# Weight and table preparation taken out of its own block and woven into the network's written order

## The chip, the cores and the metric

The kernel runs on one core of a Trainium2 chip. The metric is device time in microseconds (us) of one execution. Times before are the median of three runs.

## The reference, cut to what matters

The input is x, 128 images of 64 x 256 numbers. Four layers follow, each of the form x = x + FFN(condition(x)):

```python
x = x + ffn0(warp(x, shift, angle))            # bilinear warp; ternary-weight FFN with GELU
x = x + moe(masked_attention_pool(x, kind))    # 4 experts, top 2 of 4, GELU
x = x + freq(adapter(x, language))             # low-rank adapter + layernorm; FFT -> matrix -> inverse FFT
x = x + ffn3(x @ W[category] + b[category])    # ternary-weight FFN, silu(gate) * up

def weight_quant(w):                           # the ternary weights of ffn0 and ffn3: 5 matrices of 256 x 1024
    scale = 1.0 / clip(mean(abs(w)), 1e-5)
    return clip(round(w * scale), -1, 1) / scale
```

Three things depend on weights alone: the five ternary matrices; one 256 x 256 matrix that stands for FFT, frequency weight and inverse FFT together; and a constant row for each expert (c_sum - c[e] + b2). The warp's positions depend on shift and angle alone.

## The kernel before, in words

**Two blocks.** The first (`prep`, L283 to L516) runs to its end on every engine before the second (`network`, from L519) begins. In `prep`, ScalarE queues the loads of all tables (L356 to L367, the largest is moe_w2 with 4 MB); VectorE works out the warp's positions (L422 to L489); SyncE stores them to HBM (L344 to L348). Then come: an identity in f16 (L493); GELU of an expert bias spread into columns (L373, L496, L498); on TensorE the frequency matrix in two steps (L390, L404) and the experts' constant rows (64 matmuls at L396, 2 at L398, 8 at L411), with copies by ScalarE (L376) and VectorE (L500, L502, L505). Last, VectorE quantises the five matrices one after the other: sum of absolute values (L510), total over partitions by TensorE (L416), scale (L512, L513), and three passes over 128 x 2048 (L514 to L516). The raw matrices go through two tiles, so the third load waits until the first matrix is quantised (L350).

**The network** treats four images at a time (32 sets). Each engine has threads, one for each stage, written as generators; a `yield` ends a step. One string per engine (`ORDER`, L109) says which thread does its next step, and the engine runs its steps in exactly that order: a step that waits holds all that stand behind it.

```python
def weave(eng, **threads):
    live = {name[0]: thread for name, thread in threads.items()}
    for thread in live.values():
        next(thread)
    for name in ORDER[eng]:
        next(live[name], None)
```

The letters on VectorE are: c coordinates of a set (L812), w warp (32 steps a set: 16 x 8 products at L836, sums at L840 to L851), f front (ffn0), a attention and router, p plan of a block of sets for the experts, e eviction of an expert tile, r, b and l the last two layers. On GpSimd: g one window gather (L1172, 16 a set), s scatter to the experts' list (L1192), y fetch of expert outputs (L1206), f and b small roots. On SyncE: g, x, m, r loads and regrouping of a set, z the zero-fill of the experts' lists in HBM (L717; 17 MB from a zeroed tile), w and l expert weights and rows, c, b, o, s the rest. On TensorE: f, a, e, b, l.

When the network begins, VectorE sets the mask and a weight tile to fixed values (L1147, L1148); then SyncE's first load (L649) goes out; gathers, hats on ScalarE (L1256) and products follow. The first front needs its set's four images warped and regrouped (L682, tile c). The ternary matrices are read by TensorE at L1428 and L1434, the first of them by the first front.

Of the kernel before, what the change touches and what calls it, by code (L numbers as in the profile page):

```python
# [21 lines left out]
P = 128  # L22
# [33 lines left out]
UNITS = NU * GT  # L56
VIRT = 2 * EXP
# [31 lines left out]
class Chain:  # L89
# [10 lines left out]
    def spaced(self, ins):  # L100
# [10 lines left out]
        "ccwwwwwwwwwwwwwwwwwwwwwwwwwwwwwwwwwwwwcfwfwfwffwfwwfwwfwfwfwwffwfwwfwwfwfwffwfwwwwwwwwfwwwwcfafafwffwwaaafwfawaw"  # L111
        "awfafwfawawaafffwwawfawawawfafafwawawaaaffrwwwwfwwwwwwawawfwfwafwafawcfwafawawafawawaaawawafafafawawaffwafpawpap"
        "wpfpwpwpfpfpfpwpwwpffpwpwpwpwwwfwwwwwwcwwwafaffffwawawfawwwwfwwaaafafwfffawawaawwfwwaafaaaawefawfaffafaawwwwwwfw"
        "wwwwcwwweaawfwafafaffwwwwwafawawawafawaaweawawawafafafwaaawaapfffpwpwpwpfpwpwpwepfpfpfwpwpwpffpwpwwcewwffwwfwfwf"
        "fwawawwefwwaaafwwfwfwffefawawafawaaaawfawawawawfafafwawawaffaawwwwwwcfwwbebfrfffwfawafwwfawawawbfwfwfwaffwawfawa"
        "fawaweaaawbabaawfafaffawafawaawbwbfwwwwwwwwcwbeawawbbwafawafwfwffwlawalafawawawaafwawawawawawawlfeafwaffafwaapfp"
        "wpwpfpwepwpfpfpfpwpwpwpwpffpwpwewcffwfwfwwffwwawefawlfwrwabawawfwfwfffwwabawfawawwfawawaaawfawfawfawawalffawawea"
        "waafwwcfwfwfwlffwafawwfwalawawlbwfwfwfweafffawawfawawfafafawwwffawawawawawalwabafawaawbelwwwwlalfaflwflfbfcwwwfa"
        "wawfalwfwfwfweffwwfawfalawfafwafwawaafwwwafawawawawabawabawaarwfwwewwwcwlafafwfwwafafwawwlwlbfwalawaeafawawaawfw"
        "afwaffafwawawafawbeafawaapfpwpfwpffpfpwpwepwplpwpwpwpwpwpwpwewfwfwwfwfwffwcafawlwfwalawafwfwfffwawfawawawawwfawa"  # L120
        "aawawfawfafawalweffawawalaabwfbbwwwfwflfwfwwfwfawalflwalwalawbefwfcfffawawawfalawfawaalwfafawfawawwawffawawawawa"
        "awfwlewlblwlabarwwwcwawawwalwfbfbfabffabalawaleafaalblwfawawawawawawfawfafffalaawbwwwwwfelwflwlwflflfwwffwwwwwlw"
        "fwcwwwwfwfwfwalaelflfwlabawabwrwwwalafawafawalaalwlblbfbfwbaffafwabawweafawalabafaapwpfpwplpfwplplfplpwpwpwpwpff"
        "pwplpwwewfwlwfwwfwlfwlflfwlawafwcwfawawelawfbfwbfffarlawlalwlfawawefawwbfbfabfawbbffwwwelwwbawafawawlawlawlawlla"
        "wafaafwfwwfwlfwwcfwwwfawawwlflbelblfarfaffwawwfwwwwlafawbababfbfbfawffawaawwwlwlblwlweafawawlawawafawafafwwaalfl"
        "fclwlwfwwfwlawafwefwfffwlawafawwwwwwlaflawlalafafafaawwbffbwreawawawawafawlawawawaawcwbwwlblalblabfwfwbfwfafweaw"
        "awwwlbwfawawlalalflawawaawwwlwwalawawafafafweaffwafawaapwpwplplplplpbpfpbpwprpfpfwpfwpwpwlwwffwwbwlelblflbfbfwfc"
        "blffwwwwwlflwlblfawawwlwfwwelfawfaffwawwwfwwwlflawlawblebfrfafffawawawaawlwwwwwblblelblabafbawawawlafawafafwaafw"
        "elblfflwlwfawlawcwwwlfwfawfaffwawwfwwwlflwlaflfawfffebabawrawawaaclfwawwaflafalblalbafbafbafwawlbaawwwwlflelflww"
        "bfwlfwaffafwwwwwwlafawafwwfwlfwlfwlwlawawaffeababawaaarawawawafacawalawwaawwlblblwlbfbabafwfwffwlwwweawawalblwlw"  # L130
        "lwfawwafalawawawaaalawawawawafawafwalaapleplfplpffwpfpbpbpwprpfpwpwplpwpwwpflfwlfwlwlwffwbwbeblbbwwcffwfwlfwlblf"
        "lfwwwwwlfwwwflwwfeafwafffwwwfwwfwcawawbablrlflwwleafwfffawawawawawlaawfaaaaaaaelalflalfaafwfwbfwblbfbwbfawalwelf"
        "lwlfwwfffwwblfwweafawalwwwwfwfwfwlaflflawlacawbabafraawwawawlawawawawawaalaalellfwfwflffababwbwbwbawawlflalflwwl"
        "bfwfwfaffwawaflawawefawaawwlflalaflafwawabafbafarawaawcwwwlfwwwwwwlwlfelalafwfwbafbafbabwlbwwwafawlalalflawwabaa"
        "wlfwfwfffwwwealafawawawafawawalaaplplplpfpwpfwpbpfbpffprpwpwwplpwepfpfwfwlfwlflfwlwcwwwlbwbfbwbbfwwlwlwwelflfwff"
        "fwblfwwfwlwfwfwfwffwwwwwwwlfblblfrlefwfwfwcwwlwwwwwwlwlwlalawwwebawbawbablbwwwwlwlwlwelblwwwwwwwlwwewwwwlwlwlwla"
        "webawbarawlawawaawwlwlalawlabawbabawbwlbwaffawawaalflellfbfffflfflffflfflllbbfrffffleaalllalaabablbaababaaaallll"
        "eblaaaaaaaaaaalffllllfaafbfbfffraaalebablbalblblafaaaaaflbaaaaaaaaalaaelplflpfpfpppppppppplpppfflffffffllllffbeb"
        "frfffflllllfbbblbbfelblflflflfflfllllebbrlllellbbbbblaalblllelaaalelalalalaaaaalllblblrelllblblbbblbleaaaaaalala"
        "lalaabbrllalallbbbblbeaaallblllaaaaaaaalaaaaaaaaapaappplplplplpppppppppebblrllllbbbblbellllbllllllelleblbllrlbbb"  # L140
        "eblblllblellllllllblblrelllblblbbblblellllbbrlllllebblbbbllllbllellllbbrelllllbbblebbllllbelllllllllblblrlllblbl"
        "bblblbllllbblllllbblbbbllllbllllllllllllllllll",
    "gpsimd":
# [139 lines left out]
def prep(nc, t, g):  # L283
# [8 lines left out]
    with ExitStack() as ctx:  # L292
# [47 lines left out]
        def _(sp):  # L340
            for i, name in enumerate(BITW):
# [7 lines left out]
                if i >= 2:  # L349
                    sp.wait_ge(s_q, i - 1)  # L350
# [1391 lines left out]
```

## Time and profile before

| what | us |
|---|---|
| median of 3 runs (lowest, highest) | 2682.69 (2677.75, 2686.18) |
| the profiled execution's own time | 2682.12 |
| its span, first to last instruction | 2680.2 |
| TensorE busy | 2109.7 (79%) |
| VectorE busy | 1800.7 (67%) |
| ScalarE busy | 1626.1 (61%) |
| GpSimd busy | 987.5 (37%) |

### The profile page before, as it was taken

The page shows a single profiled execution, that of the slowest core. Times are in us where ns is not written, and L with a number is a line of the kernel's source. Part 1 is how long each engine was busy: PE and PEld are TensorE (multiplying, and loading weights), DVE is VectorE, ACT ScalarE, POOL GpSimd, SP SyncE. Part 2 cuts the span into 40 slices and gives each one's busy share as a digit, 9 for nine tenths or more (in the row PEclk, how much of TensorE's full clock was granted, in tenths as well). Part 3 has the DMA queues.
Part 4 walks back from the last instruction along what each step waited for, and adds up shares of the span by engine and source line. Part 5 has one row for each costly group of instructions (what it writes and reads, how often), then busy time and mean ns, then how long its engine had stood idle before and what let it go on. Part 6 is the DMA issues. An engine that isn't in the chain of part 4 may idle for free. (4 is left out here: it accounts for less than half of the span.)

```text
span 2680.2 us, 50696 instructions
## 1 busy us (share of the span) xinstructions
PE 2109.7 (79%) x12000; PEld 1623.6 (61%) x12000; DVE 1800.7 (67%) x7954; ACT 1626.1 (61%) x2787; POOL 987.5 (37%) x1092
## 2 busy tenths in 40 slices
PE   4004488787888888889888988888889999999975
PEld 2002267566666666667666666666667787777753
DVE  3457778677777778788887877777776554443444
ACT  0004356556756766668777766777767776657552
POOL 0034544544544444444544444444442220211110
PEclk9555589899988999999999999999999999999976
DMA  4552334444344455554544544454455446436432
GB/s 156 200 178 65 97 114 131 122 139 131 108 142 130 118 147 144 158 157 144 157 144 145 162 139 140 145 153 132 146 162 183 147 123 191 138 125 197 139 108 55
DMA packets 291314, 375.93 MB, mean 140 GB/s; under 512 B 127138, under 2 KB 234055, under 8 KB 276044
## 3 DMA queue, kind: packets, MB, share of 16 engines
q1 hardware_dynamic: 260016, 297.02, 36.8%
q0 software_dynamic: 28672, 68.21, 8.9%
q10 hardware_dynamic: 2332, 7.47, 0.7%
q8 instruction: 100, 1.64, 0.3%
q14 instruction: 194, 1.59, 0.2%
HBM read 291.23 MB, written 72.93 MB: 136 GB/s over the span
## 5 line engine op out<-in xcount | busy, mean ns | idle before, releaser
L1172 POOL DMA_INDIRECT w_win<-in_windows,w_idx x512 | 523.5, 1023 | 866.6 <-DMA w_win<-in_windows,w_idx 621.2
L836 DVE TENSOR_TENSOR w_prod<-w_win,w_hat 128x36 f32<-128x36 f32 x4096 | 536.3, 221 | 331.2 <-issue 328.6
L1547 PE MATMUL bank<-moe_w,moe_hidden_T 128*128 x2528 | 643.5, 396 | 28.9 <-DVE moe_y L1043 24.1
L1531 PE MATMUL bank<-moe_xT,moe_w_tile 128*128 128x256 f32 (+1 forms) x3008 | 651.6, 362 | 11.1 <-ACT moe_xT L1331 5.8
L1531 PEld LDWEIGHTS bank<-moe_xT,moe_w_tile 128*128 128x128 f32 x3008 | 524.4, 199 | 87.7 <-issue 13.5
L1547 PEld LDWEIGHTS bank<-moe_w,moe_hidden_T 128*128 128x128 f32 x2528 | 473.5, 197 | 107.8 <-issue 48.1
L1348 ACT ACTIVATE moe_hidden_T<-bank,moe_b 128x256 f32<-128x256 f32 (+1 forms) x752 | 286.9, 436 | 195.9 <-PE bank L1531 155.8
L1206 POOL DMA_INDIRECT moe_y_back<-moe_out_sorted,rows_back x128 | 127.6, 997 | 287.1 <-DMA moe_y_back<-moe_out_sorted,rows_back 148.0
L1348 ACT ACT_TABLE_LOAD x139 | 178.3, 1283 | 70.7 <-PE bank L1531 50.7
L1192 POOL DMA_INDIRECT moe_in_sorted<-c,rows x128 | 134.0, 1047 | 227.4 <-DMA moe_in_sorted<-c,rows 87.9
L1129 DVE SCALAR_TENSOR_TENSOR hidden_back<-bank,back_stats,hidden_back 128x512 f32<-128x512 f32 x128 | 95.4, 745 | 126.0 <-ACT hidden_back L1388 116.9
L1388 ACT ACT_TABLE_LOAD x115 | 147.5, 1283 | 2.4
L1428 PE MATMUL bank<-L_w_ternary,q1T_front 128*128 128x512 fp8e4 x256 | 86.4, 423 | 53.3 <-DVE hidden_front L884 48.9
L1416 PE MATMUL bank<-ident_f,q_front 128*128 128x128 f16 x128 | 14.3, 242 | 136.6 <-DVE q_front L871 136.1
L1256 ACT ACTIVATE w_hat<-w_t 128x512 f32<-128x512 f32 x64 | 40.4, 632 | 127.5 <-DVE w_out L851 110.5
L1428 PE MATMUL bank<-L_gate_ternary,q1T_back 128*128 128x512 fp8e4 x256 | 85.6, 419 | 38.2 <-DVE hidden_back L1129 33.4
L884 DVE SCALAR_TENSOR_TENSOR hidden_front<-bank,front_stats,L_b_rows 128x512 f32<-128x512 f32 x128 | 95.2, 744 | 20.8 <-PE bank L1428 13.6
L1388 ACT ACTIVATE hidden_back<-bank,back_stats 128x512 f32<-128x512 f32 x128 | 88.0, 687 | 31.0 <-PE bank L1428 27.7
L1318 ACT ACTIVATE q_front<-hidden_front,half_magic,front_tile_stats 128x1024 f16<-128x1024 f32 x64 | 79.6, 1243 | 43.4 <-DVE front_tile_stats L890 37.3
L1318 ACT ACTIVATE q_back<-hidden_back,half_magic,back_tile_stats 128x1024 f16<-128x1024 f32 x64 | 79.3, 1240 | 39.0 <-DVE back_tile_stats L1136 33.5
L1274 ACT ACTIVATE hidden_front<-hidden_front 128x1024 f32<-128x1024 f32 x64 | 67.7, 1059 | 55.1 <-DVE hidden_front L884 47.9
L1416 PEld LDWEIGHTS bank<-ident_f,q_front 128*128 128x128 f16 x128 | 9.5, 107 | 147.1 <-DVE q_front L871 143.3
(260 smaller groups left out, 3840.6 us busy)
## 6 DMA issues: line engine op xcount, KB each, us to landing
moe_w_tile<-in_moe_w SPq DMA_DIRECT2D x94, 1024.0 KB
L_cond_W<-in_L_cond_W SPq DMA_DIRECT2D x128, 256.0 KB
adapters<-in_adapter SPq DMA_DIRECT2D x128, 192.5 KB
gamma_beta<-in_gamma_beta SPq DMA_DIRECT2D x128, 128.0 KB
moe_x<-moe_in_sorted SPq DMA_DIRECT2D x64, 256.0 KB
moe_out_sorted<-moe_y SPq DMA_DIRECT2D x64, 256.0 KB
x_front<-in_x SPq DMA_DIRECT2D x32, 256.0 KB
w_win<-in_windows,w_idx POOLq DMA_INDIRECT x512
```

The source lines that it names most:

```text
L836: ins = v.tensor_tensor(out3, win, hy, ALU.mult)
L884: v.scalar_tensor_tensor(HBA[:, n * 512:(n + 1) * 512], A0[:, :], sa[:, DQ][:, one(u)], b1B[:, n * 512:(n + 1) * 512], ALU.mult, ALU.add). ...
L1129: v.scalar_tensor_tensor(hb, B1[:, :], sbk[:, DQ][:, one(u)], hb, ALU.mult, ALU.mult).then_inc(E["b_hb"], 1)
L1172: gp.indirect_dma_start(out=V[:, g_ * WLEN:(g_ + 1) * WLEN], out_offset=None, in_=t["windows"], in_offset=bass.IndirectOffsetOnAxis(ap=idx ...
L1192: gp.indirect_dma_start(out=XS, out_offset=bass.IndirectOffsetOnAxis(ap=pos[par][:, c:c + 1], axis=0), in_=C1[:, u * D:(u + 1) * D], in_of ...
L1206: gp.indirect_dma_start(out=YG[:, c * D:(c + 1) * D], out_offset=None, in_=YS, in_offset=bass.IndirectOffsetOnAxis(ap=posb[:, c:c + 1], ax ...
L1318: return s.activation(to[:, :], hidden[:, :], ACT.Identity, bias=hmag[:, :], scale=scale)
L1348: ins = s.activation(hT[:, (f % (2 * FPU)) * TILE:(f % (2 * FPU)) * TILE + width(n)], (H0, H1)[r % 2][:, (f % FPU) * TILE:(f % FPU) * TILE ...
L1388: s.activation(HBB[:, n * 512:(n + 1) * 512], B0[:, :], ACT.Silu, scale=sbk[:, 6 * TT + u:6 * TT + u + 1]).then_inc(E["b_silu"], 1)
L1428: last = te.matmul(bank[:, :], q1t[:, d * QT + u * P:d * QT + (u + 1) * P], w[:, d * F + n * 512:d * F + (n + 1) * 512], start=(d == 0), s ...
L1531: last = te.matmul((H0, H1)[r % 2][:, (f % FPU) * TILE:(f % FPU) * TILE + width(n)], W1[n % 3][:, d * F + f * P:d * F + (f + 1) * P], XT[: ...
L1547: last = te.matmul(Y[:, u * D:(u + 1) * D], hT[:, (f % (2 * FPU)) * TILE + u * P:(f % (2 * FPU)) * TILE + (u + 1) * P], ap(moe2, weight + ...
```

## The change

`prep` becomes `prepare` and keeps only the table loads, the first two raw loads, and the warp's positions with their stores. All other work of it becomes one more thread, `init`, with the letter i: 37 steps on VectorE, 10 on TensorE, 3 on ScalarE, 3 on SyncE (raw loads three to five). Each engine waits for the table loads (`s_ld`) at the network's start. Users wait: the first front for two quantised matrices (`i_q` >= 2), and everything whose tiles share memory with the preparation's (expert rows and weights, `XB`, adapters, category weights) for `i_end`, which VectorE gives after its last step. Banks change: the totals go to B2, the constant rows through B1, H0 and H1. All order strings are new, for the whole network.

```diff
+NLD = 16 * (13 + 4)
 ORDER = {
     "vector":
-        "ccwwwwwwwwwwwwwwwwwwwwwwwwwwwwwwwwwwwwcfwfwfwffwfwwfwwfwfwfwwffwfwwfwwfwfwffwfwwwwwwwwfwwwwcfafafwffwwaaafwfawaw"
+        "ciiiciiiiwiiwwiwiwiwiwwiwwwiwwiwiwiwiwiiwwiwiwiwwwwwwiwiwiwwiwwiwciwififwfwffwwwwwiwwifwiwfwwifiwfwfffwwfwwwwfww"
     "gpsimd":
-        "gggggggggggggggggggggggfggggggfggggfggggggfgggggfggggfgsgsgsggsggggfggggfggsggsfgsgsggggggfgggggfggggfgsggsgsgsg"
+        "gggggggggggggggggggggggggggfggggggfggggggfggggfgggggggfgggggfggsgsfgsggsggfggggggfgsgsggsgfgsgggfgggggfgggggggfg"
     "tensor":
-        "fffffffffaaaffaaffaaafffffaaafafaafafafffffaaeaefefefaeafeaeeeaeafefefeefefeaeeeaeaeeeefaefaeefaeaefaeeeeeeefeef"
+        "iiiiiiiifififffffffaaafffaafaafaffffaaaffffaaaafaffffaafafffeeeafefaefaeaefeeaeeefeefefefaeefaeaeeefefeeeefaeaef"
     "sync":
-        "xxggmzzzzcrrgrrgrrgrrogbbmxrrgorrgbmxrrgwwlwrroglmrrlwxgyorlwrgymlwrrxygwlyrrlwgyowlyrmwrylgxrlwrgoymlwrrxygwlob"
+        "ggxxmzzzizirrigrrgrrcrrgobbrrmgxrrgobrrmgxrrgowwwllrrgmxwlrrgyowlrrygwlmyrroxgwlylrrygmwlwyxwrrlygowrrlgmyxwlrry"
...
         @block.sync
-            for i, name in enumerate(BITW):
...
+            for i in range(2):
+                sp.dma_start(raw[i][:, :], t[BITW[i]]).then_inc(s_raw[i], 16)
+            sp.wait_ge(s_geo, 1)
+            sp.dma_start(frD, fr[:, :]).then_inc(s_out, 16)
...
             sp.wait_ge(s_out, 64)
...
+            def init(_):                                      # SyncE
+                for i in range(2, len(BITW)):
+                    yield
+                    sp.wait_ge(E["i_q"], i - 1)
+                    sp.dma_start(raw[i % 2][:, :], t[BITW[i]]).then_inc(s_raw[i], 16)
...
+            def init(_):                                      # VectorE
+                yield
+                v.tensor_copy(idb[:, :], ident).then_inc(E["i_id"], 1)
+                yield
+                v.memset(gb5[:, :], 0.0).then_inc(E["i_set"], 1)
...
+                for i, name in enumerate(BITW):
+                    r = raw[i % 2]
+                    yield
+                    dve.wait_ge(s_raw[i], 16)
+                    v.tensor_reduce(wsum[:, i:i + 1], r[:, :], AX.X, ALU.add, apply_absolute_value=True).then_inc(E["i_sum"], 1)
+                    yield
+                    dve.wait_ge(E["i_tot"], i + 1)
+                    yield from ch.spaced(v.tensor_scalar(wmean[:, i:i + 1], B2[:, 4 * i:4 * i + 1], 1.0 / (D * F), 1e-5, ALU.mult, ALU.max))
...
+                    v.tensor_scalar(wq[name][:, :], r[:, :], 1.0, None, ALU.min, saturate=False).then_inc(E["i_q"], 1)
+                yield
+                dve.wait_ge(E["i_k5"], 1)
+                v.tensor_copy(K5[0:5, :], B1[0:5, 0:D]).then_inc(E["i_k5c"], 1)
+                yield
+                dve.wait_ge(E["i_fm"], 1)
+                yield from ch.spaced(v.tensor_copy(freqM[:, :], Y[:, :]))
+                yield
+                dve.wait_ge(E["i_kb"], 1)
...
+                dve.wait_ge(E["i_q"], len(BITW))
+                dve.sem_inc(E["i_end"], 1)
...
+            def init(_):                                      # TensorE
+                for ri, terms in enumerate((((0, 0), (1, 1)), ((1, 0), (0, 2)))):
+                    yield
...
+                for i in range(len(BITW)):
+                    yield
+                    pe.wait_ge(E["i_sum"], i + 1)
+                    te.matmul(B2[:, 4 * i:4 * i + 1], ones[:, :], wsum[:, i:i + 1], start=True, stop=True).then_inc(E["i_tot"], 1)
+                yield
+                pe.wait_ge(E["i_gbc"], 1)
+                for i in range(EXP * NFB):
+                    te.matmul(B1[0:5, 0:D], gb5[:, 5 * i:5 * i + 5], moe2[:, i * D:(i + 1) * D], start=(i == 0), stop=False)
...
+                pe.wait_ge(E["i_fac"], 2)
...
+                last.then_inc(E["i_fm"], 1)
+                yield
+                pe.wait_ge(E["i_k5c"], 1)
...
+                last.then_inc(E["i_kb"], 1)
```

Counted in the strings:

| where | before | after |
|---|---|---|
| warp steps ahead of the first plan step, VectorE | 113 | 126 |
| warp steps ahead of the first eviction, VectorE | 152 | 163 |
| front, attention steps ahead of the first expert step, TensorE | 27, 18 | 31, 19 |
| l, b, e steps left after the last warp step, VectorE | 230, 105, 27 | 189, 88, 23 |
| expert, l, b steps left after the last front step, TensorE | 173, 120, 50 | 110, 86, 35 |
| y steps left after the last gather, GpSimd | 52 | 40 |

## Rows read from the trace of the kernel before

**Rows 1.** The page's 40 slices of 67 us: TensorE's granted clock in tenths.

```profile
PEclk9555589899988999999999999999999999999976
```

**Rows 2.** Windows: length, busy us of each engine (instructions), clock, DMA share, GB/s.

```profile
97.00:135.00 38.00, 0.00 (x0) 0.00 (x0) 5.09 (x11) 4.89 (x9) 6.13 (x6) 0.50 0.72 282
...
345.00:1000.00 655.00, 539.98 (x2927) 424.12 (x2925) 489.45 (x2501) 403.61 (x753) 314.60 (x346) 0.93 0.44 128
1000.00:2000.00 1000.00, 863.54 (x5085) 671.49 (x5084) 787.86 (x3636) 721.85 (x1222) 459.02 (x503) 0.95 0.51 148
2000.00:2600.00 600.00, 559.15 (x3387) 443.91 (x3386) 292.39 (x878) 399.50 (x649) 111.49 (x130) 0.97 0.50 154
```

**Rows 3.** Timeline around the block's end: start, us, engine, what, idle before.

```profile
29.57 0.44 SPq L348 DMA_DIRECT2D w_offsets_all<-w_offsets  x1
...
95.26 1.23 DVE L516 TENSOR_SCALAR L_down_ternary<-raw 128x2048 fp8e4<-128x2048 f32 x1
...
97.11 0.27 DVE L1147 MEMSET mask<- 128x258 f32 x1 [0.62 <-PEq L292]
...
99.55 0.64 SPq L649 DMA_DIRECT2D w_frac<-w_frac_all  x1
```

**Rows 4.** DMA issues before 260 us: count, KB each, median us to landing.

```profile
moe_out_sorted<-moe_w_tile SPq DMA_DIRECT2D x8, 1024.0 KB, 16.7
...
raw<-in_L_gate SPq DMA_DIRECT2D x1, 1024.0 KB, 4.8
...
w_offsets_all<-w_offsets SPq DMA_DIRECT2D x1, 16.0 KB, 1.9
```

**Rows 5.** Groups by line before 160 us: busy us, mean ns, idle before.

```profile
L396 PE MATMUL bank<-moe_w,gelu_b_columns 128*5 128x256 f32 x64 | 14.0, 379 | 0.0
L510 DVE TENSOR_REDUCE weight_sums<-raw 128x1 f32<-128x2048 f32 x5 | 11.4, 2281 | 0.0
...
L514 DVE TENSOR_SCALAR raw<-raw,weight_scales 128x2048 f32<-128x2048 f32 x5 | 6.4, 1286 | 0.2
...
L404 PE MATMUL bank<-dft,freq_A 128*128 128x256 f32 x16 | 3.7, 386 | 0.0
...
L505 DVE COPY moe_offset_rows<-bank 128x512 f32<-128x512 f32 x2 | 1.4, 692 | 1.8 <-PE bank L411 1.7
...
L513 DVE RECIPROCAL weight_scales<-weight_means 128x1 f32<-128x1 f32 x5 | 0.8, 164 | 0.2
```

**Rows 6.** Timeline of the network's first two sets on VectorE and TensorE.

```profile
134.56 3.87 DVE L836 TENSOR_TENSOR w_prod<-w_win,w_hat 128x36 f32<-128x36 f32 x32 [21.47 <-issue]
...
157.05 0.87 DVE L836 TENSOR_TENSOR w_prod<-w_win,w_hat 128x36 f32<-128x36 f32 x6 [17.43 <-issue]
...
164.40 0.61 DVE L851 TENSOR_TENSOR w_out<-w_cols 128x256 f32<-128x256 f32 x1
...
168.55 4.22 DVE L836 TENSOR_TENSOR w_prod<-w_win,w_hat 128x36 f32<-128x36 f32 x32 [3.54 <-issue]
...
178.65 4.22 DVE L836 TENSOR_TENSOR w_prod<-w_win,w_hat 128x36 f32<-128x36 f32 x32 [4.69 <-issue]
...
185.66 0.61 DVE L851 TENSOR_TENSOR w_out<-w_cols 128x256 f32<-128x256 f32 x1
...
198.99 0.61 PE L1416 MATMUL bank<-ident_f,q_front 128*128 128x128 f16 x4 [106.74 <-DVE q_front L871]
...
202.18 0.75 DVE L884 SCALAR_TENSOR_TENSOR hidden_front<-bank,front_stats,L_b_rows 128x512 f32<-128x512 f32 x1
```

**Rows 7.** L390's matmuls before 34.5 us, and after 34.7: ns min/median/max.

```profile
L390 PE MATMUL bank<-dft,freq_w x12: 601/631/792, 29.3 to 34.1; 128*128 128x256 f32 x12
...
L390 PE MATMUL bank<-dft,freq_w x21: 379/379/601, 34.1 to 38.7; 128*128 128x256 f32 x21
```

**Rows 8.** Timeline: TensorE's first instruction for the experts.

```profile
335.46 0.90 PE L1516 MATMUL bank<-const,moe_x 128*128 128x128 f32 x3 [0.54 <-DMA moe_x<-moe_in_sorted]
```

**Rows 9.** The page's group of the fetches of expert outputs on GpSimd.

```profile
L1206 POOL DMA_INDIRECT moe_y_back<-moe_out_sorted,rows_back x128 | 127.6, 997 | 287.1 <-DMA moe_y_back<-moe_out_sorted,rows_back 148.0
```

More of the change, by code:

```diff
@@ L115 @@
[L115 to L124, printed above, removed]
@@ L552, in network @@
         XA = [sb(f"x_front{i}", TT * D) for i in range(2)]
-        XB = [sb(f"x_back{i}", TT * D) for i in range(2)]
         C0 = sb("c0", TT * D)
@@ L577, in network, with sb1 @@
         plan = sb("plan", 4 * GT, I32)
-        W1 = [sb(f"moe_w1_tile{i}", NDB * F) for i in range(3)]
+        A2h = sb("adapter_hidden_T", QT)
+        bn = sb("bn_stats", TT * 6)
+        mv = sb("mean_var", TT * 4)
+        sbk = sb("back_stats", 32)
+        sv = sb("back_tile_stats", 8)
+        W1 = [sb("moe_w1_tile0", NDB * F)]
+        first = ExitStack()
+        def sb1(name, cols, dt=F32):
+            return first.enter_context(nc.sbuf_tensor(name, [P, cols], dt))
+        raw = [sb1(f"raw{i}", 2 * F) for i in range(2)]
+        dft = sb1("dft", 5 * NDB * D)
+        wf = sb1("freq_w", 2 * NDB * D)
+        fA = sb1("freq_A", 2 * NDB * D)
+        gb = sb1("gelu_b1", EXP * NFB)
+        gb5 = sb1("gelu_b1_columns", EXP * NFB * 5)
+        b2e = sb1("moe_b2", D)
+        sel = sb1("sum_column", 5)
+        K5 = sb1("moe_offsets", D)
+        pick = sb1("offset_picks", EXP * P)
+        wsum = sb1("weight_sums", len(BITW))
+        wscale = sb1("weight_scales", len(BITW))
+        prepare(nc, t, {**g, **locals()})
+        first.close()
+        W1 += [sb(f"moe_w1_tile{i}", NDB * F) for i in (1, 2)]
+        XB = [sb(f"x_back{i}", TT * D) for i in range(2)]
         XL = sb("moe_x", TILE // P * D)
@@ L792, in _ @@
                   weights=each(weights_in, range(GT)), y_out=each(moe_out, range(GT)), back=each(back_in, q_),
-                  cond=each(last_in, q_), store=each(store, q_))
+                  cond=each(last_in, q_), store=each(store, q_), init=each(init, range(1)))
             for par in range(2):
@@ L1152, in _ @@
                   last=each(last, q_), plan=each(make_plan, range(NBK)), experts=each(evict, range(GT)),
-                  warp=each(warp, q_), coords=each(coords, q_))
+                  warp=each(warp, q_), coords=each(coords, q_), init=each(init, range(1)))
         @block.gpsimd
@@ L1406, in _ @@
             weave("scalar", front=each(front, q_), attend=each(attend, q_), back=each(back, q_), last=each(last, q_),
-                  experts=each(experts, range(UNITS)), hats=each(hats, q_))
+                  experts=each(experts, range(UNITS)), hats=each(hats, q_), init=each(init, range(1)))
         @block.tensor
@@ L1648, in _ @@
+            pe.wait_ge(s_ld, NLD)
             q_ = range(NQ)
             weave("tensor", front=each(front, q_), attend=each(attend, q_), back=each(back, q_), last=each(last_part, q_),
-                  experts=each(experts, range(UNITS)))
+                  experts=each(experts, range(UNITS)), init=each(init, range(1)))
 def kernel(**inputs):
```

335 lines of the change are left out of this document (158 added, 177 removed).

## Prediction

> **What bounds the kernel now.** I read the windows first. From 345 us to 2000 TensorE is busy 82 to 86% of the time and VectorE 75 to 79%; from 2000 to 2600 TensorE is busy 93% and VectorE 49% [rows 2]. So TensorE sets the pace from the first expert tile on, with VectorE close behind until the warps are done. Before that TensorE does little: its first instruction for the experts is at 335.46 [rows 8], and its granted clock is at half in the slices up to there [rows 1]. The start is serial. The last quantising pass ends at 95.26 + 1.23 = 96.5 us, and the network's first instruction runs at 97.11 [rows 3]. In the 38 us that follow VectorE is busy for 5.1 us [rows 2]: its warp steps wait for gathers, which crawl beside the zero-fill (21.47 us of idle before the first products, 17.43 before the next) [rows 6]. The chain of waits reaches back only to the last fifth of the span, so I argue from stages: the start is a delay in front of all, and the question is how much of it the change removes and what then stands in its place.
>
> **What the change removes at the start.** The tables' last store goes out at 29.57 [rows 3] and lands 1.9 us later [rows 4]: 31.5. With the same 0.62 us of change of block and the same 97.11 to 99.55 = 2.44 us of fills [rows 3], SyncE's first load goes out at 31.5 + 0.6 + 2.4 = 34.5 rather than at 99.55: 65.0 us earlier. That is the most that the start can give; gathers, zero-fill and hats follow with it, since nothing of theirs needs the moved work.
>
> **What it adds on VectorE.** One matrix costs 2.28 (sum), 1.29, 1.23 and 1.23 (three passes; L515 is like L516) and two short ones of 0.16: 6.35 us [rows 3, 5]; five make 31.8, beside some 4 us of copies. VectorE runs its string in order, so what counts is the place of each step.
> - Seven i steps stand ahead of the first warp step: columns, sum and two of the passes of the first matrix, some 6.5 us. They fall into the 21.47 us in which it waited for gathers: nothing. Six more (6.35 us) stand ahead of the second image's products and fall into the 17.43: nothing. If that cover were gone they would cost 12.8.
> - Five (1.23 + 2.28 + 0.16 + 0.16 + 1.29 = 5.1) stand among the second image's steps, where VectorE has no idle time: 5.1 us. The first pair of images, out at 165.0 [rows 6], loses that.
> - Ten steps stand among the next pair's: 1.2 ahead of it, 5.1 within its first image and 4.9 within its second: 11.2 us. VectorE was idle for 3.54 and 4.69 us there [rows 6], partly to read offsets into registers, which stays. What is absorbed lies between 0 and 8.2; I take about half, 3.9: a loss of 7.3.
>
> So the second pair, out at 186.27 [rows 6], comes 65.0 - 5.1 - 7.3 = 52.6 us earlier, at 133.7. Four last steps of the fifth matrix (3.9 us) then stand ahead of the first front's scaled input: its transposes (198.99) [rows 6] can be ready 48.7 us earlier, at 150.3. Between these and the first half's eviction (202.18) [rows 6] the new string puts seven warp steps for one, and two copies of at most 0.69 [rows 5]. One warp step takes (185.66 - 164.40) / 16 = 1.33 us [rows 6]; 6 x 1.33 + 1.4 = 9.4 us. The first front's matrices are thus served about 39 us earlier than before. That is a delay of f only: later strings mix both kinds alike.
>
> **What it adds on TensorE.** The first two groups run at once (33 us on), when nothing else is there. But all five totals and the 64 matmuls of the constant rows stand ahead of the first front's transposes. The fifth sum ends some 2.4 us before the second pair, at 131.3, so the 64 run from 131.9. They took 14.0 us [rows 5]; before them TensorE has been idle but for totals, so they may begin at the low clock. The one stretch that shows both levels is L390's: 631 ns a matmul at first, 379 once it had run [rows 7]. All 64 at the low rate would take 14.0 x 631 / 379 = 23.3: done between 145.9 and 155.2, against 150.3. Cost 0 to 4.9 us; I take 0, since L390's rate rose within its own stretch. The frequency step (3.7 us [rows 5], or 6.2 at the low rate) stands ahead of the first half, beside the 9.4 us of VectorE's: nothing, and 3.7 to 6.2 if VectorE were not the later.
>
> The Trainium skill ("TensorE: Matmul & The Clock Gate", Part 1: The HAM clock gate) says that the throttled state is the default and activity releases it. Rows 7 agree with it. By it the 64 matmuls begin slow; if none rose, the sum would be 4.9 us worse.
>
> **What it adds on SyncE.** The third to fifth raw loads now stand in SyncE's order behind the zero-fill's issues, each behind a wait for a quantised matrix. The third goes out once the first matrix is done, at about 72 us (134.56 - 65 = 69.6, a step of 1.33, a pass of 1.23). A raw load took 4.8 us alone, one of the zero-fill 16.7 [rows 4]. I need the third by its sum at about 98; 72 + 16.7 = 88.7 is early enough. The fourth follows the second matrix (about 95) and is wanted at 113; the fifth about 111, wanted at 128. Covered by VectorE's other work; 11.9 us each if not. Behind the waiting loads stand the last zero-fill, the regrouping and the next set's positions, none wanted sooner. `i_end` comes after 48 warp steps, and only adapters, category weights and expert loads wait for it: covered, as the experts need their plan, far later.
>
> The Trainium skill ("DMA: Bandwidth & Descriptors", Issuing engines are not separate DMA queues) says that transfers of all queues share the same 16 engines and interleave. It speaks against moving the raw loads beside the zero-fill, and the 16.7 against 4.8 agrees. In the sum this is the covered 11.9 us; uncovered it is a rival below.
>
> **From the first front to the end.** The first plan step stands behind 126 warp steps where 113 stood, the first eviction behind 163 for 152: at 1.33 us, 17.3 and 14.6 us later against the warp. 52.6 - 17.3 = 35.3 and 52.6 - 14.6 = 38.0: the experts begin some 37 us earlier, near 299. From there TensorE has the same work at the same share, so the gain stays. Work left at the end differs by the new strings, in either direction (below); I take nothing for it. Sum against the profiled execution: 2682.1 - 37 = **2645 us** (it lies 0.6 below the median of the runs, 2682.69, which changes nothing). Terms unknown: absorption (-4.3 to +3.9), clock (0 to 4.9), warp steps: 2635 to 2656.
>
> **Rivals.**
> - *The new strings also fill the middle better.* After the last warp step 189 l, 88 b and 23 e steps are left, where 230, 105 and 27 were: more TensorE work beside the warps. For it: 14 to 18% of TensorE's time up to 2000 is idle [rows 2]. If its share there rises by two points of 1655 us, 33 us more: 2612. Against: VectorE has 20% left.
> - *The tail's good stretch shrinks.* 110 expert steps for 173 are left after the last front. If about 180 us of work moves from the 93% stretch to the 86.4% one [rows 2], that costs 180 x 93.2 / 86.4 - 180 = 14 us; with the clock's 4.9: 2664.
> - *The raw loads hold the chain.* If each of three comes 11.9 us late, 36 us go: 2681, no change. Against: the times above.
> - *GpSimd's fetches block the gathers* (slower). A y step that waits for its block's last tile holds all gathers behind it. The 128 fetches waited 287.1 us, 148.0 for their own landings [rows 9]; the other 139 is for others. The new string takes 88 of them ahead of the last gather, not 76. If the waits for others grow by more than 37 us where the warp is late, the gain is gone; if they double with half of it on the path, 70 us: 2715. Against: in the middle VectorE has some idle time to catch up.
>
> **How the numbers follow.** Forecast (2632 to 2656) 0.50; better middle (2600 to 2632) 0.17; shrunk tail (2656 to 2674) 0.15; raw loads, no change 0.07; fetches, slower 0.11. A measurement here tells about 0.3%, 8 us, from nothing. Faster 0.50 + 0.17 + 0.15 = 0.82, same 0.07, slower 0.11. The range 2602 to 2670 leaves out most of the last two and the ends of the others, 0.2 together.
>
> **What would show it.** Right: SyncE's first network load near 34.5; the second pair's output near 134; first transposes near 150; TensorE's first expert instruction near 299; its share from there on as before. VectorE would show no idle time for raw tiles. Wrong: the 64 matmuls ending after 155; TensorE's share from 345 to 2000 off by a point (17 us); GpSimd's waits at L1206 grown beyond 37 us; idle time of VectorE at L836 with gathers late because a y step stood ahead. What could upset it most is the length of all strings: they are new as a whole, and any stall late in them is not in this sum.

## The result, and the profile after

Over ten executions of each on one chip the changed kernel takes 2606.62 us (median; 2589.16 to 2613.75), the kernel before 2680.06: a ratio of 0.9718 (95% interval 0.9692 to 0.9743), about 75 us off by the ratio (73 by the medians) where the forecast took 37 off. The time lies inside the forecast range of 2602 to 2670; the gain is twice the forecast, and it falls where the prediction put its rival of a better middle (2600 to 2632). The profiled execution of the changed kernel took 2611.19 us, with a span of 2609.4.

(In the diff of the change, ahead of the prediction, SyncE's new string lacks one letter: it begins `ggxxmzzzizirrigrrgrrgcrrgobb`.)

The first view is the timeline of the changed kernel, in order of time (start, us, engine, line, what, idle before). It answers to [rows 3], [rows 6] and [rows 8].

```profile
29.50 0.43 SPq L334 DMA_DIRECT2D w_offsets_all<-w_offsets  x1
...
34.43 0.64 SPq L576 DMA_DIRECT2D w_frac<-w_frac_all  x1
...
75.10 1.05 DVE L780 TENSOR_TENSOR w_prod<-w_win,w_hat 128x36 f32<-128x36 f32 x8 [25.11 <-issue]
...
77.29 0.34 SPq L727 DMA_DIRECT2D raw<-in_L_gate  x1
...
95.03 0.34 SPq L727 DMA_DIRECT2D raw<-in_L_up  x1
...
103.67 0.59 DVE L795 TENSOR_TENSOR w_out<-w_cols 128x256 f32<-128x256 f32 x1
...
109.81 0.59 SPq L727 DMA_DIRECT2D raw<-in_L_down  x1
...
131.22 16.82 PE L1671 MATMUL bank<-moe_w,gelu_b_columns 128*5 128x256 f32 x64
132.08 0.61 DVE L795 TENSOR_TENSOR w_out<-w_cols 128x256 f32<-128x256 f32 x1
...
144.20 0.69 DVE L815 TENSOR_SCALAR q_front<-c,front_stats 128x256 f16<-128x256 f32 x2
...
148.49 0.40 PE L1413 MATMUL bank<-ident_f,q_front 128*128 128x128 f16 x4
148.73 3.67 PE L1679 MATMUL bank<-dft,freq_A 128*128 128x256 f32 x16
...
158.00 0.74 DVE L830 SCALAR_TENSOR_TENSOR hidden_front<-bank,front_stats,L_b_rows 128x512 f32<-128x512 f32 x1
...
301.85 1.09 PE L1518 MATMUL bank<-const,moe_x 128*128 128x128 f32 x4 [2.57 <-DMA moe_x<-moe_in_sorted]
```

The start came nearly as summed: SyncE's first load at 34.43 (34.5 forecast), the second pair's output at 132.69 (133.7), the first transposes at 148.49 (150.3), the first half's eviction at 158.00, 44 us earlier than before (39), the first expert instruction at 301.85 (299). So 33.6 of the 70.8 us by which the two profiled spans differ (2680.2 and 2609.4) are there when the experts begin.

The other half comes after. The next two rows give, for the kernel before and then for the changed one, the whole stretch from the first expert instruction to the end. Their columns are the window, its length, the busy us (and instructions) of TensorE, its weight loads, VectorE, ScalarE and GpSimd, then the granted clock, the DMA share and GB/s.

```profile
335.46:2680.20 2344.74, 2019.78 (x11656) 1572.29 (x11656) 1611.01 (x7122) 1553.01 (x2665) 894.04 (x989) 0.94 0.48 140
```

```profile
301.85:2609.40 2307.55, 2001.62 (x11644) 1567.51 (x11644) 1589.77 (x7049) 1567.87 (x2668) 879.39 (x979) 0.94 0.48 142
```

Nearly the same number of matmuls (11,656 and 11,644) takes 37.2 us less. TensorE's idle time in it falls from 2344.7 - 2019.8 = 325.0 us to 305.9, its busy time from 2019.8 to 2001.6. [rows 2] split this stage at 1000 and 2000 us. The stretch in which the two kernels part is narrower, and the next rows show it: 550 to 1100 us, before and then after.

```profile
550.00:1100.00 550.00, 456.64 (x2544) 356.63 (x2542) 417.13 (x2100) 353.62 (x642) 262.12 (x287) 0.93 0.46 132
```

```profile
550.00:1100.00 550.00, 473.00 (x2741) 370.71 (x2740) 421.20 (x1990) 376.65 (x662) 243.83 (x269) 0.94 0.50 145
```

In these 550 us the changed kernel does 197 matmuls more. At before's rate there (550 / 2544 = 0.216 us each) they are worth 42.6 us. VectorE is as busy in both (417 and 421 us), so what the new order wins is not work taken from VectorE. It is matmuls of one kind put where TensorE had too few. Counted by line in this stretch, those of the last two layers rise from 480 to 732, those of the experts from 1359 to 1369, and those of the front and the attention fall from 705 to 640. One line of the last layer and one of the front, before and then after (busy us, mean ns, idle before):

```profile
L1619 PE MATMUL bank<-L_cond_W,xT_last 128*64 128x256 f32 x80 | 10.0, 388 | 0.0
L1428 PE MATMUL bank<-L_w_ternary,q1T_front 128*128 128x512 fp8e4 x72 | 24.4, 425 | 7.4 <-DVE hidden_front L884 5.9 <-issue 1.5
```

```profile
L1621 PE MATMUL bank<-L_cond_W,xT_last 128*64 128x256 f32 x112 | 14.0, 388 | 0.0
L1425 PE MATMUL bank<-L_w_ternary,q1T_front 128*128 128x512 fp8e4 x66 | 22.0, 418 | 15.1 <-DVE hidden_front L830 13.1 <-issue 1.1 <-ACT q1T_front L1309 0.9
```

The outputs of the last layer show where the old strings lack this work. In the kernel before (first fence) the first set's output is written at 746 and 757 us, and the next set's not until 928; in the changed one (second fence) at 692 and 698, and then at 771.

```profile
746.35 0.47 DVE L1144 SCALAR_TENSOR_TENSOR x_back<-bank,back_tile_stats,x_back 128x256 f32<-128x256 f32 x1
757.10 0.48 DVE L1144 SCALAR_TENSOR_TENSOR x_back<-bank,back_tile_stats,x_back 128x256 f32<-128x256 f32 x1
...
927.53 0.48 DVE L1144 SCALAR_TENSOR_TENSOR x_back<-bank,back_tile_stats,x_back 128x256 f32<-128x256 f32 x1
```

```profile
692.43 0.47 DVE L1092 SCALAR_TENSOR_TENSOR x_back<-bank,back_tile_stats,x_back 128x256 f32<-128x256 f32 x1
697.71 0.48 DVE L1092 SCALAR_TENSOR_TENSOR x_back<-bank,back_tile_stats,x_back 128x256 f32<-128x256 f32 x1
771.04 0.47 DVE L1092 SCALAR_TENSOR_TENSOR x_back<-bank,back_tile_stats,x_back 128x256 f32<-128x256 f32 x1
```

Over the next ten sets, outputs follow each other every 60 to 86 us in both kernels, from the first output of a set to the first of the next. The old strings leave one gap of 181 us between the first two sets; the new ones have none.

### The profile page after: what moved, and what is told of

Same layout as the page of the kernel before. It is cut to its first block and busy times, and to the rows that moved or that the text cites. A ratio compares the mean times of both kernels' runs of the same rounds, so it can differ in the third digit from the quotient of the medians.

```text
span 2609.4 us, 50733 instructions
## 1 busy us (share of the span) xinstructions
PE 2099.5 (80%) x12000; PEld 1620.6 (62%) x12000; DVE 1789.2 (69%) x7954; ACT 1648.1 (63%) x2802; POOL 988.8 (38%) x1092
## 5 line engine op out<-in xcount | busy, mean ns | idle before, releaser
L780 DVE TENSOR_TENSOR w_prod<-w_win,w_hat 128x36 f32<-128x36 f32 x4096 | 530.3, 220 | 285.0 <-issue 282.1
L1533 PE MATMUL bank<-moe_xT,moe_w_tile 128*128 128x256 f32 (+1 forms) x3008 | 644.7, 359 | 6.6 <-ACT moe_xT L1318 5.4
L1335 ACT ACTIVATE moe_hidden_T<-bank,moe_b 128x256 f32<-128x256 f32 (+1 forms) x752 | 288.8, 437 | 175.1 <-PE bank L1533 150.3
L1043 DVE SCALAR_TENSOR_TENSOR c_adapter<-c_adapter,mean_var,gamma_beta 128x256 f32<-128x256 f32 x64 | 52.8, 863 | 67.4 <-POOL mean_var L1199 67.2
L1011 DVE SCALAR_TENSOR_TENSOR x_back<-moe_y_back,gates_back,x_back 128x256 f32<-128x256 f32 x128 | 56.0, 479 | 50.6 <-issue 29.3
```

The costliest lines, as they stand in the source:

```text
L780: ins = v.tensor_tensor(out3, win, hy, ALU.mult)
L1335: ins = s.activation(hT[:, (f % (2 * FPU)) * TILE:(f % (2 * FPU)) * TILE + width(n)], (H0, H1)[r % 2][:, (f % FPU) * TILE:(f % FPU) * TILE ...
L1533: last = te.matmul((H0, H1)[r % 2][:, (f % FPU) * TILE:(f % FPU) * TILE + width(n)], W1[n % 3][:, d * F + f * P:d * F + (f + 1) * P], XT[: ...
```

## The experiments

Theory A: the earlier start is carried to the end, and the new strings cost some 17 us ahead of the experts and win more than that after. Rival B: the new strings win only together with the early start, and win nothing on the block. Rival C: the strings win nothing at all, and the early start brings everything.

### Strings alone, thread alone

The first run keeps the block of before and takes the new strings without the letter i; the second keeps the thread and takes the old strings, with the i steps at the same counts of warp steps.

```diff
 # block, new strings
-        "ccwwwwwwwwwwwwwwwwwwwwwwwwwwwwwwwwwwwwcfwfwfwffwfww..."
+        "ccwwwwwwwwwwwwwwwwwwwwwwwwwwwwwwwwwwcwffwfwffwwwwww..."
 # thread, old strings (SyncE)
-        "ggxxmzzzizirrigrrgrrgcrrgobbrrmgxrrgobrrmgxrrgowww..."
+        "xxggmzzzizirrigrrgrrgcrrogbbmxrrgorrgbmxrrgwwlwrro..."
```

> The kernel before with its preparation block as it was, but with the new order strings, their i letters left out. Theory A: start and strings are two separate gains. The new strings put the experts' start some 17 us later against the warp (335 to about 352) and win some 40 us after it, since TensorE's share from there on is higher: about 2657 us (2647 to 2667). Rival B: the new strings need the early start to be of use; with the block ahead they bring nothing or cost the 17 us: 2680 to 2697. Rival C: the strings bring nothing at all and the early start brings everything: 2680 to 2697 here too, told from B by the next run.

> The changed kernel with the old order strings; the i steps stand in them at the same counts of warp steps as in the new ones, and the first category load stands behind six regroupings. Theory A: the warp starts some 52 us earlier and with it all that follows in the old order, so the experts start near 283 and the end comes near 2630 (2620 to 2640). Rival B gives the same here. Rival C (the start brings everything): 2600 to 2612.

Measured: strings alone 2660.17 us, ratio 0.9902 (0.987 to 0.9934); thread alone 2631.4, ratio 0.9806 (0.9751 to 0.9861). The first expert instruction of each, block with new strings first:

```profile
353.32 1.11 PE L1516 MATMUL bank<-const,moe_x 128*128 128x128 f32 x4 [2.41 <-DMA moe_x<-moe_in_sorted]
```

```profile
285.93 1.09 PE L1518 MATMUL bank<-const,moe_x 128*128 128x128 f32 x4 [1.09 <-DMA moe_x<-moe_in_sorted]
```

| kernel | experts begin | ratio | 2680.06 x ratio, less the start |
|---|---|---|---|
| block, old strings (before) | 335.5 | 1 | 2345 |
| thread, old strings | 285.9 | 0.9806 | 2342 |
| block, new strings | 353.3 | 0.9902 | 2300 |
| thread, new strings (after) | 301.9 | 0.9718 | 2303 |

The table separates the two halves. The thread brings the experts 49.5 us (old strings) or 51.5 us (new strings) forward, and the rest of the run is unchanged by it. The new strings delay the experts by 17.9 or 15.9 us, as the prediction had it (17.3), and make all that follows some 40 us shorter. These rests hold to about 15 us for the thread with old strings (four executions) and 7 to 9 us for the two kernels with new strings. They set the start of one profiled execution against the ratio of many. From the profiled executions alone the rests are 2345, 2367, 2319 and 2308 us in the table's order, so the new strings are shorter there too, by 26 us with the block and 60 with the thread. A holds. B had 2680 to 2697 us for the strings alone and C 2600 to 2612 for the thread alone; both are out.

### The start held back

The changed kernel with 17 more fills of 1.76 us ahead of SyncE's first load: nothing but the start is late.

```diff
+            for _ in range(17):
+                ch.link(v.memset(H[:, 0:2 * F], 0.0))
             v.memset(MK[:, :], -NEG).then_inc(E["mk0"], 1)
```

> The changed kernel with 17 fills of 128 x 2048 (about 1.8 us each, 31 us in all) ahead of the network's first fill on VectorE, so that SyncE's first network load goes out about 31 us later and nothing else changes. Theory A, a delay at the start is carried to the end one for one: about 2638 us (2630 to 2645), the experts' start at about 333. Rival: the strings have slack that takes a delay of the start up, so that less than half of it is left: under 2622.

Measured: 2633.59 us, ratio 0.9822 (0.977 to 0.9875). The experts begin at 334.98, 33.1 us later than in the changed kernel and where before has them; the end comes 27 us later by the medians. The start is carried, less a little that the interval does not tell from nothing. What is left of the gain, 1.8% with the experts at before's time, is that of the order after them.

### The zero-fill later

The first pair's gathers still crawl beside the zero-fill (25.11 us of idle at 75.10 above). Here its four issues on SyncE stand later.

```diff
-        "ggxxmzzzizirrigrrgrrgcrrgobbrrmgx..."
+        "ggxxmiirrigrrzgrrzgcrrzgobbzrrmgx..."
```

> The changed kernel with one string changed: SyncE issues the four zero-fills one by one behind the first regroupings instead of ahead of them. Theory A: the first gathers then take about 2.8 us instead of 7, the first pair of images comes out about 20 us earlier (104 to about 85), but the quantising steps lose part of their cover; first transposes about 12 us earlier, the end near 2595 (2588 to 2603). Rival: regroupings now queue behind zero-fill and the raw loads come later against the steps that want them, so nothing is won: 2604 to 2612.

Measured: 2601.71 us, ratio 0.971 (0.966 to 0.976): within A's range, but not told apart from the changed kernel. The outputs of the first pairs in this run:

```profile
80.54 0.60 DVE L795 TENSOR_TENSOR w_out<-w_cols 128x256 f32<-128x256 f32 x1
...
106.08 0.61 DVE L795 TENSOR_TENSOR w_out<-w_cols 128x256 f32<-128x256 f32 x1
...
142.17 0.62 DVE L795 TENSOR_TENSOR w_out<-w_cols 128x256 f32<-128x256 f32 x1
```

The first pair comes 23 us earlier and the second 26. Then the fills go out (from 111.8, 148.0, 179.1 and 200.5 us on) and the lead melts: 19 us at the third pair, 12 at the fourth, 6 at the fifth. The experts begin at 297.47, 4.4 us earlier. So the fill's cost to the gathers moves with the fill.

### Two passes of each matrix left out

> The changed kernel without two of the three quantising passes of each matrix (the ternary matrices are then not the reference's): ten passes of 1.23 to 1.29 us fewer on VectorE, of which some 7 us stand on the way to the second pair's output by the prediction's sum. If that sum is right: first transposes some 6 to 9 us earlier than 148.5 and the end 5 to 8 us earlier, 2598 to 2603. If the passes were covered throughout: both unmoved, 2605 to 2609. Both are near what a measurement tells, so the transposes decide.

This kernel leaves out two of the three passes over each matrix, so its results are not the reference's.

```diff
-                    yield from ch.spaced(v.tensor_scalar(r[:, :], r[:, :], wscale[:, i:i + 1], MAGIC, ALU.mult, ALU.add))
-                    yield from ch.spaced(v.tensor_scalar(r[:, :], r[:, :], MAGIC, -1.0, ALU.subtract, ALU.max))
+                    yield
+                    yield
```

Measured: 2614.33 us, ratio 0.9761 (0.9713 to 0.981), no faster. From the timeline of this run:

```profile
94.08 1.13 DVE L780 TENSOR_TENSOR w_prod<-w_win,w_hat 128x36 f32<-128x36 f32 x8 [13.13 <-issue]
...
103.75 0.61 DVE L795 TENSOR_TENSOR w_out<-w_cols 128x256 f32<-128x256 f32 x1
...
146.55 0.40 PE L1413 MATMUL bank<-ident_f,q_front 128*128 128x128 f16 x4
```

Ten passes fewer move the first pair by nothing (103.75 for 103.67): VectorE idles 13.13 us ahead of the second image's products, where it idled 7.21 with the passes. The second pair's output comes 1.2 us earlier (131.45 for 132.69) and the first front's scaled input 3.3 us earlier (141.64 for 144.89). The transposes move by 1.9 us only, as they stand behind the 64 matmuls in both kernels; so the scaled input tells more than they do. Of the some 7 us of passes that stood uncovered on the way to the second pair by the prediction's sum, 1.2 show there; the gathers covered the rest.

### Moving only the last layers

Three runs tried to move the steps of the last two layers alone, and a fourth to let steps pass each other in the old strings where one is ready sooner. The edit is in the strings; one line of TensorE's in the second of them:

```diff
-        "eefeeeeefeeefeeaeeaeeafeefeefeaefeeeaeaefaeaefefeefeeefeaeabefabfefbfeaeaeeaeafefeaeefefefeeabeabeaeleeblaefabfa"
+        "eefeeeeefeeefeeaeeaeeafeefeefeaefeeeaeaefaeaefefeefeeefeaeaefafeffeaeaeeaeafefeaeefeeeeeeebeeeeeeeeeeeeeeeeeebee"
```

> The changed kernel with its new strings, in which only the steps of the last two layers (y, b, l, r and their loads and stores, on all engines) are put back to where the old strings have them against the experts' evictions: the same for the first set, some 100 us later from the second set on, decaying to nothing at 2300 us. All else keeps its order. Theory P (the new strings win because the last layers' sets start a set and a half earlier and fill TensorE beside the warps): the 40 us won after the experts' start go again, 2632 to 2655. Rival Q (the win lies in the order of front, attention and expert steps): 2600 to 2618, no change from 2607.

> The kernel before, with its block and its old strings, in which only the steps of the last two layers are put where the new strings have them against the experts' evictions: some 100 us earlier from the second set on. Theory P: 25 to 45 us of the 2680 go, 2635 to 2655, with TensorE's first expert instruction unmoved near 335. Rival Q: 2670 to 2690; also if steps put earlier only make their engines wait.

> The preparation as a thread under the old strings (2631 before), with the last layers' steps placed early as in the run on the block. Theory P: both gains add, since the start does not cost the 17 us that the new strings spend ahead of the plan: 2631 less 25 to 45, 2586 to 2606, at or below the changed kernel's 2607. Rival Q: 2620 to 2640.

> The kernel before with its block. The old strings are kept in the large, but a step may pass others that the old order begins up to 20 us earlier, where it is ready sooner; the last layers' sets stay at their old places against the experts. Theory P (the win of the new strings is in the earlier place of the last layers): nothing to gain, 2668 to 2695. Rival L (it is the finer order that they have better, wherever the sets stand): 2630 to 2662.

Measured: 3245.78 (ratio 1.2115), 3281.32 (1.2229), 3241.84 (1.2099) and 2923.0 us (1.0892): every expectation missed, on both sides alike. In the first three the gap went where it was meant to go: the outputs of the first two sets stand at 727 and 918 us in the first, 783 and 872 in the second, 736 and 826 in the third. But GpSimd's small roots f and b kept the order that they had among themselves, and on TensorE the steps of front, attention and experts lost theirs against each other, where the first expectation has them keep it. So much else changed that the four runs say nothing on where the sets should stand. What they do show is the price of the order as a whole. The first of them, 550 to 1100 us:

```profile
550.00:1100.00 550.00, 400.89 (x2009) 304.50 (x2007) 330.80 (x1567) 269.22 (x485) 191.32 (x216) 0.84 0.38 110
```

2009 matmuls for the changed kernel's 2741, all engines less busy, and the granted clock at 0.84 for 0.94. Which of the displaced steps cost the time was not traced.

### Seams: old strings up to a time, new ones after, and the reverse

A seam leaves both orders as they are, except for the steps around one time. All steps that begin before the time stand in the one order, all later ones in the other. TensorE's line with the seam at 440 us, old to new, against the old strings:

```diff
-        "eefeeeeefeeefeeaeeaeeafeefeefeaefeeeaeaefaeaefefeefeeefeaeabefabfefbfeaeaeeaeafefeaeefefefeeabeabeaeleeblaefabfa"
+        "eefeeeeefffffafaaefeeefeeeaeeaeefeeaeaeeefaeeefeeaeafefaefeefeaeaeaeaeefefaeefeefeefeaeaefaeefefefaebaeaeaefeeef"
```

> The kernel before with its block. Every step that it began before 600 us keeps the old strings' order; all later steps stand in the new strings' order. Theory S (the new strings lose some 17 us ahead of the experts and win some 40 after 600 us, separably): experts begin near 335 as before, and the end comes some 40 us earlier, 2630 to 2652. Rival E (the win hangs on the new strings' early part, or the seam costs it): 2656 to 2690.

> The mirror image: the kernel before with its block; steps that the new strings begin before 600 us in the changed kernel stand in their order, all later ones in the old strings' order. Theory S: the experts begin some 17 us later, near 353, and nothing is won after: 2688 to 2712. Rival E: 2650 to 2680.

> The preparation as a thread under the old strings up to 600 us and the new ones after it. Theory S: the start's gain (2631 under the old strings throughout) and the late win add without the 17 us: 2582 to 2605, at or below the changed kernel's 2607. Rival E: 2610 to 2640.

> The kernel before with its block, the old strings up to 440 us, the new ones after (seam at 600 us: ratio 0.995). Theory V: 2638 to 2660, a ratio of 0.984 to 0.992. Rival U: 2664 to 2690.

> The preparation as a thread, the old strings up to 440 us, the new ones after: as the run with the seam at 600 us (2621), but with the seam ahead of the stretch in which theory V places the win. Theory V: more of the win is kept, 2588 to 2608. Rival U (a seam of any place costs about the same): 2612 to 2630.

> The kernel before with its block; the new strings' order up to 1100 us, the old strings' after. By the traces the block under the new strings does the TensorE work that the old strings end at 557 us 19 us later, and that of 1075 us 19 us earlier, and is even with it from there on. Theory V (the whole win is made in that stretch, where the old strings have nothing of the last two layers between the first set and the second): the win is kept, 2652 to 2674 at a kernel before of 2682. Rival W (it is made after 1100 us): 2685 to 2715.

> The mirror image: the old strings' order up to 1100 us, the new strings' after. Theory V: the gap has passed, nothing is won, 2678 to 2705. Rival W: 2640 to 2668.

| kernel | ratio (interval) | matmuls 550 to 1100 us | of the last two layers | 181 us gap |
|---|---|---|---|---|
| block, old to new at 440 | 0.9932 (0.9899, 0.9966) | 2740 | 664 | none |
| thread, old to new at 440 | 0.9719 (0.9659, 0.9779) | 2742 | 728 | none |
| block, old to new at 600 | 0.9946 (0.9919, 0.9974) | 2618 | 620 | none |
| thread, old to new at 600 | 0.9745 (0.9709, 0.978) | 2603 | 616 | none |
| block, new to old at 600 | 1.0017 (0.9992, 1.0042) | 2528 | 480 | there |
| block, new to old at 1100 | 1.0067 (1.0029, 1.0105) | 2739 | 664 | later |
| block, old to new at 1100 | 1.007 (1.0038, 1.0102) | 2543 | 484 | there |
| thread, old strings | 0.9806 (above) | 2545 | 476 | there |
| block, new strings | 0.9902 (above) | 2723 | 664 | none |

In the table, block is the kernel with its preparation block and thread the one with `init` woven in. Of the times, theory S has only the run from new to old at 600 us (2695.31); block and thread with the seam there (2677.86 and 2621.14) fall to rival E, with 14.5 us won by the block (2680.06 x 0.0054) where S had 40. At 440 us the block (2655.52) is in V's range by its time and just outside by its ratio, the thread (2608.83) just outside. With the seam at 1100 us one run (new to old, 2695.09) falls to W and its mirror image (2702.35) to V, so neither theory holds as it was put. The traces say why.

First, the matmuls: all four kernels that keep the old order through this stretch, or from 600 us on, do 2528 to 2545 of them, all five that have the new order throughout it 2723 to 2742 (2741 in the changed kernel), block or thread, whatever stood before or comes after. The difference is the last two layers': 476 to 484 of their matmuls in the four (480 in before), 664 to 732 in the five.

Second, a seam costs. Here is the seam at 440 us in the block's kernel, and the same stretches of before under it:

```profile
335.00:550.00 215.00, 172.26 (x858) 133.73 (x858) 157.22 (x827) 120.71 (x235) 106.61 (x117) 0.89 0.41 120
550.00:700.00 150.00, 123.62 (x692) 97.32 (x692) 108.59 (x552) 86.89 (x176) 67.87 (x76) 0.92 0.42 126
700.00:1100.00 400.00, 353.15 (x2048) 277.15 (x2048) 316.03 (x1478) 293.70 (x498) 184.95 (x203) 0.97 0.51 148
```

```profile
335.00:550.00 215.00, 177.16 (x940) 141.20 (x941) 160.22 (x829) 123.59 (x243) 102.83 (x116) 0.93 0.42 121
550.00:700.00 150.00, 118.76 (x642) 93.11 (x640) 109.84 (x554) 87.33 (x174) 71.44 (x79) 0.93 0.46 133
700.00:1100.00 400.00, 337.88 (x1903) 263.52 (x1903) 307.29 (x1547) 266.29 (x468) 190.68 (x208) 0.93 0.46 132
```

82 matmuls are lost around the seam (858 for 940; 18 us at 0.216) and 195 won after it (692 + 2048 for 642 + 1903; 42 us): 24 us, against 18 measured. The block's kernel with the new strings throughout has no seam and still does only 875 matmuls from 335 to 550 us, 65 fewer than before. Its experts begin 18 us later, so this does not settle how many of the 82 are the seam's.

Third, the run from new to old at 1100 us. Up to the seam it has the whole win. After it the old order goes on, without the steps of the last layers that the new one has done already: no set's output begins for 204 us. The outputs around it:

```profile
1125.32 0.47 DVE L1144 SCALAR_TENSOR_TENSOR x_back<-bank,back_tile_stats,x_back 128x256 f32<-128x256 f32 x1
1128.38 0.48 DVE L1144 SCALAR_TENSOR_TENSOR x_back<-bank,back_tile_stats,x_back 128x256 f32<-128x256 f32 x1
1329.09 0.48 DVE L1144 SCALAR_TENSOR_TENSOR x_back<-bank,back_tile_stats,x_back 128x256 f32<-128x256 f32 x1
```

The seam has moved the gap, not removed it. TensorE in it, 1125 to 1330 us, in this run and then in the block's kernel with the new strings throughout:

```profile
1125.00:1330.00 205.00, 164.97 (x829) 124.75 (x830) 153.72 (x777) 124.48 (x225) 99.03 (x108) 0.87 0.41 116
```

```profile
1125.00:1330.00 205.00, 178.81 (x1049) 140.28 (x1048) 155.44 (x704) 148.10 (x248) 88.39 (x99) 0.94 0.53 156
```

829 matmuls for 1049, worth 220 x 205 / 1049 = 43 us: what was won by 1100 us is gone by 1330, and the end is slower than before by about the 17 us of the later experts. 193 of the 220 are the last two layers' (115 for 308). The loss follows the gap to its new place. That is the strongest evidence here that the gap itself, and not something else in the old strings, cost most of the 40 us. It leaves open how much of the 43 us is the gap's, since the mirror image, which gets no second gap, loses time at its seam at 1100 us too (52 matmuls for before's 146 from 1100 to 1125 us, some 20 us). The gap in before, 745 to 930 us, and the same stretch of the block's kernel with new strings, read alike:

```profile
745.00:930.00 185.00, 152.49 (x846) 118.90 (x845) 140.75 (x719) 118.76 (x219) 86.04 (x95) 0.91 0.43 127
```

```profile
745.00:930.00 185.00, 159.35 (x937) 125.55 (x938) 145.78 (x691) 130.27 (x220) 84.14 (x92) 0.95 0.51 152
```

In the run from old to new at 1100 us the gap is there as in before, and then a set and a half of last layers is made up in a burst; it wins nothing and pays for the seam (ratio 1.007).

What stays open: how much of the seams' cost is the seam and how much belongs to the new strings' early part, how the 43 us divide between gap and seam, and why the old strings had the gap. No kernel was found that is clearly below the changed one; the thread with the seam at 440 us (0.9719) equals it.

## Why the prediction was wrong

- **The start, removed and added.** Right: loads, warp, transposes and first experts within 0.1 to 5 us. That it came out so closely is in part luck, as two terms in it were off. Of the passes counted as uncovered, some 7 us, 1.2 show at the second pair when they are left out. And the gathers came later than the 65.0 us forward that the sum gave them: the first products ran at 75.10 where 134.56 - 65.0 = 69.6 was expected. The reading of [rows 1] was off without effect on the sum: the first slice stands at 0.9, and only the four after it at half.
- **TensorE's 64 matmuls.** Taken between 14.0 and 23.3 us, they took 16.82, from 131.22, and ended at 148.0. The cost was taken as 0, within 0 to 4.9, and that is not quite so: the first front's scaled input was done at 144.89 and the transposes began at 148.49, right behind the 64 and two more matmuls, so they waited 3.6 us. It went no further: the first half's matmuls were done at 152.8, and VectorE's order brought their eviction at 158.00. The bound of 23.3 was too low as well. It scales by the duration of one matmul, but matmuls overlap, and the starts of [rows 7] lie (34.1 - 29.3) / 11 = 0.44 us apart at first and (38.7 - 34.1) / 20 = 0.23 later, so that 64 at the low rate would take some 27 us by estimate. The granted clock over the stretch was 0.83: matmuls of 631 ns at the lower level (1.2 GHz) at first, of 379 ns at the upper (2.4 GHz) after. The Trainium skill ("TensorE: Matmul & The Clock Gate", Part 1: The HAM clock gate) has them begin slow and be released by activity; the trace agrees: 432 ns a matmul on average, between the 379 and 631 of [rows 7].
- **Raw loads.** Issued at 77.29, 95.03 and 109.81 for 72, 95 and 111; they took 8.4, 5.8 and 5.1 us (median of issue to landing), not the 16.7 that was allowed. Nothing waited for them. The Trainium skill ("DMA: Bandwidth & Descriptors", Issuing engines are not separate DMA queues) has transfers of all queues share the engines; the 8.4 beside the same load's 4.8 in before [rows 4] agrees in sign.
- **Plan and evictions behind more warp steps.** Right: 17.3 us forecast for the plan; the strings alone delay the experts by 17.9 us.
- **The carry.** Right: 49.5 us at the experts is 52 at the end under the old strings, and 33.1 us held back is 27 under the new (the intervals are some 15 us to either side).
- **The step that failed** is "From there TensorE has the same work at the same share, so the gain stays", with its "I take nothing for it" on the new strings. The new strings were a term of the sum put at nothing, and from the experts' start they are some 40 us shorter, with the block or with the thread. TensorE's share from 345 to 2000 us went from 84.8 to 86.5%. It is the rival "The new strings also fill the middle better" that came about, at 33 us forecast for about 40, but by something more definite than a share: 252 more matmuls of the last two layers between 550 and 1100 us, where one gap of 181 us in their outputs, between 746 and 928 us, closed. The gap could be seen in the trace of before, in the last layer's outputs, set by set; the prediction counted letters left at the end of each string, and never the distance between sets.
- **The other rivals.** The tail's came in part and was outweighed: over the 600 us that end some 80 us ahead of the last instruction TensorE is busy for 545.5 us where it was 559.2 [rows 2], 14 us less, which is the price that the rival named. GpSimd's fetches did not hold the gathers more; they waited less than before [rows 9]:

```profile
L1192 POOL DMA_INDIRECT moe_y_back<-moe_out_sorted,rows_back x128 | 126.5, 989 | 264.4 <-DMA moe_y_back<-moe_out_sorted,rows_back 140.0
```

## What to carry to other kernels

When an edit replaces a static order as a whole, the order is a change of its own: run it alone on the old program and the edit alone under the old order, and take the time from the first instruction of the limiting stage to the end. Look at the outputs of each stage set by set before predicting. In this kernel an interval more than twice its neighbours was a stretch in which the limiting engine had less of one kind of work, and a count of that engine's instructions by kind shows it. The gap closed when the late stage started earlier for good; work merely moved ahead of it, up to a seam, only moved the gap.

## What the runs showed of the hardware that was not expected

The order of the steps was worth more than any of the work moved: other merges of the same steps took 9 to 22% longer (2923 to 3281 us). The granted clock was lower where TensorE idled more: 0.84 for 0.94 between 550 and 1100 us in the first of these merges. The gap alone shows it too: 0.91 beside 0.95 at its old place, and 0.87 beside 0.94 at its new one. So where an order idles TensorE, these rows have the clock lower in the same stretch too; they do not tell what part of the lost time is the clock's.
